# The last item's expert and stencil stage written out by itself in a four-stage software pipeline

### What does this kernel compute?

```python
# L2: one expert per item, erf GELU, layer norm over the row
h = gelu(einsum('bsh,bhi->bsi', x, Wi[expert_idx]) + bi_b, approximate=False)
r = einsum('bsi,bih->bsh', h, Wo[expert_idx]) + bo_b + x
f = (r - mean(r)) * rsqrt(var(r) + 1e-12) * g_b + be_b
# L3: one explicit time step; _grad, _grad2 are 3-point stencils, one-sided at the edges
Af = A_grid[None] * f[:, None]
Bf = B_grid[None] * f[:, None]
gradv_Af = _grad(Af[:, 0], 1) + _grad(Af[:, 1], 2)
gradvv_Bf = _grad2(Bf[:, 0], 1) + _grad2(Bf[:, 1], 2) + _grad(_grad(Bf[:, 2], 2), 1) + _grad(_grad(Bf[:, 2], 1), 2)
df = -gradv_Af + gradvv_Bf * 0.5
out = maximum(f + df * dt[:, None, None], 0.0)
```

### What was edited?

The pipeline runs one written-out body less (`STAGES - 2`), and each engine then runs a function of its own for the `last` stage of item 31. In it

- all four hidden parts of the expert go to banks of their own (G0, G2, G1, ST0), the wait for the previous item's result (`stencil_read`) now stands ahead of the first of them, and the second expert matmul goes to ST1 and ST2, one bank for each half of the rows, with both first halves of the sum ahead of the second halves;
- VectorE adds and takes statistics by half; it subtracts the mean and multiplies by gamma while GpSimd makes the reciprocal root, then multiplies by that and adds beta in one operation for each half;
- the products with the coefficients and the differences, GpSimd's before, are VectorE's;
- the stencil matmuls take f32 operands directly, 8 matmuls in place of 16, those of the second derivative first, and nothing is split;
- the result is read from two banks, one for each half of the rows.

The core of the diff (the two new semaphores and the calls at the end of each engine's program left out, and `edges` split in two functions with the same operations):

```diff
+        def tensor_end(pe):
+
+            pe.wait_ge(ex1_loaded, 16)
+            pe.wait_ge(x3T_ready, 1)
+            pe.wait_ge(stencil_read, 1)
+            for j, dst in enumerate((G[0], G[2], G[1], ST[0])):
+                hidden_part(pe, dst, w_ex1, x3T, j).then_inc(ex1_done, 1)
+            pe.wait_ge(ex_hidden_ready, 1)
+            pe.wait_ge(ex2_loaded, 16)
+            for r in range(CH):
+                output_part(pe, ST[1 + r], w_ex2, r, 0)
+            pe.wait_ge(ex_hidden_ready, 3)
+            for r in range(CH):
+                output_part(pe, ST[1 + r], w_ex2, r, 1).then_inc(ex2_done, 1)
+            for n, (ready, m, t) in enumerate(((end_second, secondT, prod[:, 2, :, :]), (end_first, firstT, diff[:, 0, :, :]))):
+                pe.wait_ge(ready, 1)
+                for r in range(CH):
+                    for k in range(CH):
+                        last = pe.matmul(end_rows[r], m[:, k, r * P:(r + 1) * P].bitcast(f32), t[:, k, :], start=n == 0 and k == 0, stop=n == 1 and k == CH - 1)
+            last.then_inc(stencil_done, 1)
+
+        def scalar_end(act):
+
+            act.wait_ge(x3T_done, 1)
+            act.activation(x3T[:, :, :], G[0][:, :, :], ACT.Copy).then_inc(x3T_ready, 1)
+            act.wait_ge(ex_cols_loaded, 16)
+            for j, src in enumerate((G[0], G[2], G[1], ST[0])):
+                act.wait_ge(ex1_done, j + 1)
+                last = gelu(act, src, ACT.Gelu, ex_cols, j)
+                if j:
+                    last.then_inc(ex_hidden_ready, 1)
+
+        def vector_end(dve, b):
+
+            dve.tensor_copy(dt[:, :], dt_all[:, bass.ds(b, 1)])
+            dve.wait_ge(x3_bias_ready, 1)
+            for r in range(CH):
+                dve.wait_ge(ex2_done, r + 1)
+                dve.tensor_tensor(out=y[:, r, :], in0=ST[1 + r][:, r, :], in1=x3_bias[:, r, :], op=ALU.add)
+                dve.drain()
+                dve.bn_stats(out=statB6[:, 2, r, :], in_=y[:, r, :])
+            dve.drain()
+            for r in range(CH):
+                dve.bn_aggr(out=statB2[:, 2, r, :], in_=statB6[:, 2, r, :])
+            dve.drain()
+            dve.tensor_scalar(varB[:, 2, :], statB2[:, 2, :, 1], 1e-12, None, ALU.add).then_inc(var5_ready, 1)
+            for r in range(CH):
+                dve.scalar_tensor_tensor(out=y[:, r, :], in0=y[:, r, :], scalar=statB2[:, 2, r, 0:1], in1=ex_rows[:, 1, :], op0=ALU.subtract, op1=ALU.mult)
+            dve.drain()
+            dve.wait_ge(rstd5_ready, 1)
+            for r in range(CH):
+                dve.scalar_tensor_tensor(out=f[:, r, :], in0=y[:, r, :], scalar=rstdB[:, 2, r:r + 1], in1=ex_rows[:, 2, :], op0=ALU.mult, op1=ALU.add)
+            dve.drain()
+            product(dve, 2, K_SECOND).then_inc(end_second, 1)
+            product(dve, 0, K_MIXED)
+            product(dve, 1, K_ROW)
+            edge_products(dve)
+            dve.drain()
+            dve.tensor_tensor(out=diff[:, 0, :, 1:DIM - 1], in0=prod[:, 0, :, 2:DIM], in1=prod[:, 0, :, 0:DIM - 2], op=ALU.subtract)
+            edge_sums(dve)
+            dve.drain()
+            dve.tensor_tensor(out=diff[:, 0, :, :], in0=diff[:, 0, :, :], in1=prod[:, 1, :, :], op=ALU.subtract).then_inc(end_first, 1)
+            for dst, k in ((gate, K_RIGHT), (half_w, K_LEFT), (h1, K_MIDDLE)):
+                dve.tensor_tensor(out=dst[:, :, :], in0=coef[:, k, :, :], in1=f[:, :, :], op=ALU.mult)
+            dve.drain()
+            dve.tensor_tensor(out=diff[:, 1, :, 1:DIM - 1], in0=gate[:, :, 2:DIM], in1=half_w[:, :, 0:DIM - 2], op=ALU.add)
+            dve.drain()
+            dve.tensor_tensor(out=diff[:, 1, :, :], in0=diff[:, 1, :, :], in1=h1[:, :, :], op=ALU.subtract)
+            dve.drain()
+            dve.scalar_tensor_tensor(out=field[:, :, :], in0=diff[:, 1, :, :], scalar=dt[:, 0:1], in1=f[:, :, :], op0=ALU.mult, op1=ALU.add)
+            dve.drain()
+            dve.wait_ge(stored, 16)
+            settle(dve, stored, 16)
+            dve.wait_ge(stencil_done, 1)
+            for r in range(CH):
+                dve.scalar_tensor_tensor(out=res[:, r, :], in0=end_rows[r], scalar=dt[:, 0:1], in1=field[:, r, :], op0=ALU.mult, op1=ALU.add)
+            dve.drain()
+            dve.tensor_scalar(res[:, :, :], res[:, :, :], 0.0, None, ALU.max).then_inc(res_ready, 1)
+
+        def pool_end(pool):
+
+            pool.wait_ge(ex_rows_loaded, 16)
+            pool.wait_ge(x3_for_bias, 1)
+            add_row(pool, x3_bias, x3, ex_rows[:, 0:1, :]).then_inc(x3_bias_ready, 1)
+            pool.wait_ge(var5_ready, 1)
+            rsqrt(pool, varB[:, 2, :], rstdB[:, 2, :], CH).then_inc(rstd5_ready, 1)
+
+        def sync_end(sp, b):
+
+            sp.wait_ge(res_ready, 1)
+            sp.dma_start(out[bass.ds(b, 1), :, :].rearrange("a (c p) n -> p (a c) n", p=P), res[:, :, :]).then_inc(stored, 16)
+
+        end_rows = [G[0][:, 0, :], G[1][:, 1, :]]
+
         def program(eng, body, after):
 
             def stages(i):
@@ -1201,7 +1305,7 @@
                     after[i]()
             with eng.Fori(STAGES, BATCHES) as i:
                 body(eng, i, *[i - s for s in range(1, STAGES)])
-            for i in range(BATCHES, BATCHES + STAGES - 1):
+            for i in range(BATCHES, BATCHES + STAGES - 2):
                 body(eng, *stages(i))
 
```

More of the change, by code:

```diff
@@ L151, in build_program @@
         consts_made, fold_ready, first_front_done, w_in_loaded = sem("consts_made"), sem("fold_ready"), sem("first_front_done"), sem("w_in_loaded")
+        end_first, end_second = sem("end_first"), sem("end_second")
         act1_ready, act2_ready, attnT_ready, bias_free0 = sem("act1_ready"), sem("act2_ready"), sem("attnT_ready"), sem("bias_free0")
@@ L383, in spread_inverse, with edge_products @@
             return last
-        def edges(dve):
+        def edge_products(dve):
             for a in range(2):
@@ L389, in edges, with edge_sums @@
                     lo = (DIM - 4) * side_
-                    dve.tensor_tensor(out=edge[:, a, :, side_, :], in0=f[:, :, lo:lo + 4], in1=edge_coef[:, a, :, side_, :], op=ALU.mult)
-            dve.drain()
+                    last = dve.tensor_tensor(out=edge[:, a, :, side_, :], in0=f[:, :, lo:lo + 4], in1=edge_coef[:, a, :, side_, :], op=ALU.mult)
+            return last
+        def edge_sums(dve):
             dst = diff[:, :, :, :].rearrange("p a c n -> p (a c) n")[:, :, 0:DIM:DIM - 1]
             return dve.tensor_reduce(out=dst, in_=edge[:, :, :, :, :].rearrange("p a c s j -> p (a c) s j"), axis=AX.X, op=ALU.add)
+        def edges(dve):
+            edge_products(dve)
+            dve.drain()
+            return edge_sums(dve)
         def rsqrt(pool, var, rstd, n):
@@ L1245, in _ @@
                 program(sp, sync_body, {0: late})
+                sync_end(sp, BATCHES - 1)
                 sp.wait_ge(stored, 16)
@@ L1267, in _ @@
                 program(pool, pool_body, {0: rows_here})
+                pool_end(pool)
             @block.vector
@@ L1373, in _ @@
                 program(dve, vector_body, {0: rows_here, 2: coefficients})
+                vector_end(dve, BATCHES - 1)
             @block.scalar
@@ L1392, in _ @@
                 program(act, scalar_body, {0: stencils})
+                scalar_end(act)
             @block.tensor
@@ L1451, in _ @@
                 program(pe, tensor_body, {0: front_weights, 1: late_weights})
+                tensor_end(pe)
 def columns(v):
```

### What did one profiled run look like?

The page is one execution under the profiler, slowest core; times in us unless marked ns, Lnnn a source line. Parts: engine busy times, 40 slices in busy tenths (PEclk is TensorE's granted clock), DMA queues, the critical chain, the costliest instruction groups (busy, mean ns, idle before and its releaser), DMA issues.

```text
span 2034.9 us, 42752 instructions
## 1 busy us (share of the span) xinstructions
PE 1929.8 (95%) x13120; PEld 1582.6 (78%) x13120; DVE 1420.9 (70%) x4523; ACT 1415.7 (70%) x3717; POOL 1461.3 (72%) x1194
## 2 busy tenths in 40 slices
PE   4899999999999999999999999999999999999985
PEld 3577888887888888888888778888788788888764
DVE  4777767776766876777777776777676787676542
ACT  1677676777777677777677767677767767777751
POOL 1658777777877778877777877777887777887763
PEclk9899999999999999999999999999999999999998
DMA  6333324343333343333333332433333334333230
GB/s 212 135 124 126 135 88 147 120 138 133 116 108 126 120 148 128 120 118 107 135 133 128 124 135 87 148 120 132 139 116 101 133 120 148 123 121 116 103 117 11
DMA packets 113031, 251.28 MB, mean 123 GB/s; under 512 B 19426, under 2 KB 83170, under 8 KB 96610
## 3 DMA queue, kind: packets, MB, share of 16 engines
q1 hardware_dynamic: 112850, 250.82, 35.9%
q10 hardware_dynamic: 144, 0.02, 0.0%
HBM read 242.42 MB, written 8.39 MB: 123 GB/s over the span
## 4 chain that ended last, share of the span: by engine, by line
POOL 40%; issue 30%; POOLq 26%; DVE 2%; PE 1%; DVEq 1%; ACT 0%
POOL bias L402 23%; POOL x_bias L408 4%; POOLq L1160 3%; POOL rstdB L397 3%; POOLq L1183 3%; POOL x L408 3%; POOL y L1132 3%; POOLq L1185 2%; POOLq L1187 2%; POOLq L1142 2%; POOLq L1144 2%; POOLq L1136 2%; POOL prod L405 2%; POOLq L1169 2%; POOLq L1140 2%
## 5 line engine op out<-in xcount | busy, mean ns | idle before, releaser
L402 POOL TENSOR_TENSOR bias<-mask_far,bias 128x512 f32<-128x512 f32 x512 | 693.6, 1373 | 26.5 <-POOLq L180 20.7
L297 ACT ACTIVATE probs<-probs,neg_max 128x256 f32<-128x256 f32 x1024 | 509.3, 499 | 230.3 <-DVE neg_max L360 227.9
L360 DVE CUSTOM_DVE_ANT_0 probs<-ST,bias 128x256 f32<-128x256 f32 x1024 | 382.7, 419 | 154.7 <-PE ST L244 148.1
L208 PE MATMUL ST<-ident,probs 128*128 128x128 f32 x2048 | 278.2, 274 | 2.1 <-ACT probs L297 2.1
L405 POOL TENSOR_TENSOR prod<-coef,y 128x512 f32<-128x512 f32 x192 | 252.5, 1315 | 28.6 <-issue 10.4
L208 PEld LDWEIGHTS ST<-ident,probs 128*128 128x128 f32 x2048 | 243.7, 142 | 33.0 <-ACT probs L297 4.4
L236 PE MATMUL G<-w_ff,hidden 128*128 128x256 f32 x1024 | 241.3, 385 | 0.0
L230 PE MATMUL G<-hT,w_ex 128*128 128x256 f32 x1024 | 236.6, 379 | 0.8 <-ACT hT L679 0.8
L230 PE MATMUL G<-hT,w_ff 128*128 128x256 f32 x1024 | 231.8, 385 | 5.5 <-ACT hT L290 1.1
L236 PE MATMUL G<-w_ex,hidden 128*128 128x256 f32 x1024 | 234.6, 382 | 0.0
L230 PEld LDWEIGHTS G<-hT,w_ff 128*128 128x128 f32 x1024 | 193.5, 191 | 38.8 <-ACT hT L290 13.3
(11 more groups left out here) (180 smaller groups left out, 3573.6 us busy)
## 6 DMA issues: line engine op xcount, KB each, us to landing
bias<-in_fside SPq DMA_DIRECT2D x128, 1024.0 KB, 4.8
w_ex<-in_L_cond_Wi SPq DMA_DIRECT2D x32, 1024.0 KB, 7.4
w_ex<-in_L_cond_Wo SPq DMA_DIRECT2D x32, 1024.0 KB, 9.1
ex_rows<-in_ex_rows SPq DMA_DIRECT2D x32, 384.0 KB, 4.4
xT<-in_xT SPq DMA_DIRECT2D x32, 256.0 KB, 2.8
x<-in_x SPq DMA_DIRECT2D x32, 256.0 KB, 2.7
out<-res SPq DMA_DIRECT2D x32, 256.0 KB, 2.2
mask_u<-in_mask SPq DMA_DIRECT2D x32, 64.0 KB, 1.8
```

The source lines that it names most:

```text
L208: last = pe.transpose(dst[:, c, r * P:(r + 1) * P], src[:, r, c * P:(c + 1) * P], ident[:, :])
L297: return act.activation(p, p, ACT.Exp, scale=-1.0, bias=neg_max[:, h % 2, r, h:h + 1], accum_out=denom[:, r, column(h):column(h) + 1])
L360: return dve.tensor_tensor_reduce(out=probs[:, h % RING, r, :], in0=ST[h % HEADS_PER_GROUP][:, r, :], in1=bias[:, h // HEADS_PER_GROUP % B ...
L402: return pool.tensor_tensor(out=t, in0=mask_far[:, :, :], in1=t, op=ALU.subtract)
```

### What were the times without the change?

| what | value |
|---|---|
| device time, median of 3 | 2038.17 us (2037.02 to 2039.58) |
| device time of the profiled execution | 2036.75 us |
| its span | 2034.9 us |
| PE busy | 1929.8 us (95%), 13120 instructions |
| DVE busy | 1420.9 us (70%), 4523 instructions |
| ACT busy | 1415.7 us (70%), 3717 instructions |
| POOL busy | 1461.3 us (72%), 1194 instructions |
| PE busy in the last of 40 slices of the span | 5 tenths |
| DVE, ACT, POOL busy in the last slice | 2, 1 and 3 tenths |

### What did the forecast say?

PE bounds the loop, but the last stage is a chain of lone engines. Start cost 0.45 us, then f near 2012.4, plus 4.2, 4.6 and 1.3 us on DVE: 9.9 us saved, 2028.5 us expected, between 2026.2 and 2031.5.

### What happened to the run time?

The kernel now needs 0.5% less time.

The changed kernel took 2028.74 us (2026.57 to 2029.13, median of 5 runs) against 2038.17 us before (2037.02 to 2039.58, 5 runs): a ratio of 0.995 with a 95% interval of 0.9936 to 0.9965, so 9.4 us or 0.5% less. The profiled execution took 2026.57 us, its span is 2024.7 us (before 2036.75 and 2034.9 us).

A forecast was written before the change was run, and what follows sets the result against it.

The forecast's parts named there:

- That the stage is not bound by PE: Last item's expert and stencil stage: engines work alone one after another, though PE bounds the loop; almost all POOL until 2025.3.
- The rate of a pass: Last item's products: a 128x512 product takes DVE 0.69 us with POOL idle, against 1.3 on POOL.
- the first derivative: On DVE after f in the last item: five passes of 0.69 us and the edges, 4.2 us.
- the other derivative and the field: On DVE after the first derivative: three products, an addition, a subtraction and the field, 4.6 us.
- Result and clipping: Last DVE work ahead of the store: 1.3 us, with DVE ending near 2022.5.
- The layer norm: Behind the last expert matmuls, which end near 2009.3: f is there near 2012.4, against 2015.24 before.
- addition, moments and variance of the second half: First part of the last layer norm: half an addition and half of the moments, with gaps, about 1.4 us.
- the power on GpSimd: Within the last layer norm: the power on POOL with its handovers, 0.81 us.
- scale and shift: End of the last layer norm: one DVE pass, about 0.85 us, replacing a normalise pass and two POOL passes.
- The moved wait: Start of the last stage: first expert matmuls wait for the previous item's result, costing about 0.45 us.
- PE would not be last: Final stencil: two f32 groups of 3.4 us each at half clock; PE ends near f + 7.7, DVE at f + 8.9.
- The feared counter-effect: Loop slows 0.35 us in each of 28 rounds as its program shifts, giving about 2038.5; same 0.04, slower 0.02.

### Why was the prediction right?

**The main cause.** At the end of the kernel the products and differences of the last item stood on GpSimd in one chain with everything behind them, and nothing else was left to run beside them. A 128x512 pass of this chain took GpSimd mostly 1.26 us, with some 0.15 us to the next; on VectorE such passes took 0.69 us and began 0.60 to 0.76 us apart. From the layer norm's result f to the end of the clipping it was 17.1 us before; with this work on VectorE, and without the split of the stencil operands, it is 9.6 us. The whole closing stretch, from the end of the last expert matmul to the end of the clipping, fell from 23.53 to 13.03 us, by 10.5 us. With the products and differences moved, the split and the layer norm being as before, it fell from 23.53 to 17.59 us; with them put back on GpSimd in the changed kernel it grew from 13.03 to 19.67 us. So they bring 5.9 to 6.6 of the 10.5 us. The timed difference is 9.4 us (2038.17 to 2028.74): 0.56 us go to a wait that the change moved ahead, and the rest lies within scatter.

**That the stage is not bound by PE, though PE is busy 95% of the span.** This held. The share is an average over 2000 us. In the last 26 us before, PE idled 18.3 us ahead of the final stencil, waiting for a chain of POOL, ACT and DVE operations. From the trace of the kernel before:

```profile
2020.94 4.33 POOL L405 TENSOR_TENSOR prod<-coef,y 128x512 f32<-128x512 f32 x3 [0.16 <-issue]
...
2026.66 1.54 POOL L405 TENSOR_TENSOR prod<-coef,y 128x512 f32<-128x512 f32 x1
...
2027.12 0.80 PE L283 MATMUL G<-first_parts,firstT 128*128 128x256 f32 x2 [18.29 <-DVE second_parts L1011]
...
2031.08 0.75 DVE L1056 SCALAR_TENSOR_TENSOR res<-G,dt,field 128x512 f32<-128x512 f32 x1 [0.44 <-PE G L283]
```

The prediction called the chain from the last expert matmul to 2025.3 us almost all GpSimd's. Of these 16.5 us VectorE's addition, statistics and normalise pass took 2.8 us; from 2012.58 on it is GpSimd's alone.

**The rate of a pass.** The sum used 0.69 us for a 128x512 product on VectorE with GpSimd idle, against 1.3 on GpSimd. The pass that it was read from is a subtraction of that shape and not a product; the price held all the same. After, each such pass took 0.68 to 0.69 us, and independent ones behind each other began 0.60 us apart. The Trainium skill, page VectorE: DVE Perf Modes, section on the TRN2 errata, has (N + 151) / 0.96 ns for an f32 `tensor_tensor` add, 691 ns at N = 512 elements; the trace agrees, with 0.69 us for products and subtractions too. From f on, the first derivative was put at 4.2 us and took 3.9 (2012.18 to 2016.09), the other derivative and the field at 4.6 and took 4.2 (to 2020.25), for the greater part because of that overlap of 0.09 us, four times in the first and three times in the second. Result and clipping were put at 1.3 us and took 1.57; reading the result in two passes takes 0.88 us, where one took 0.75 before.

**The layer norm.** The prediction had f complete 3.1 us behind the last expert matmul, and it was 3.39 us. The parts were: addition, moments and variance of the second half 1.53 us (put at 1.4), the power on GpSimd that makes the reciprocal root, with its handovers, 0.98 us (put at 0.81, as before; the power itself took 0.86 us in place of 0.70, while VectorE ran beside it), scale and shift 0.88 us (0.85). The kernel with the old layer norm took 3.35 us longer in the closing stretch. The halves and the fused form were not tried apart, so how the gain divides between them is open.

**Luck in the sum.** The mechanism was right, but the total is closer than its terms. For the closing stretch the prediction's terms add up to 13.2 us, and it took 13.03: the layer norm was 0.3 us too short, the two derivatives 0.3 and 0.4 us too long, result and clipping 0.3 us too short. Two small slips in its arithmetic do no harm: 2038.17 less 9.9 is 2028.3 and not 2028.5, and eight stencil instructions of 0.22 us at full clock, doubled for half clock, are 3.5 and not 3.4 us.

**The moved wait.** The first expert matmuls were to start 0.45 us late, as they now wait for the previous item's result. They started 0.56 us late: 2.96 us behind the last addition of the body before, where it was 2.40. With the wait moved behind the first hidden part it was 2.40 us again.

**PE would not be last.** The prediction had 3.4 us for a group of f32 stencil matmuls at half clock; it was 3.78 us where the whole group ran at 0.50, and 3.05 and 2.50 us in the changed kernel, where the granted clock was 0.79 on average between 2012.2 and 2020.3. All of it lay behind VectorE's passes: PE ended at 2018.64 and was read at 2020.43. The margin of 1.8 us is thin, and it depends on the clock: with only the wait moved, the first group ran wholly at 0.50 and the margin was 1.3 us. With three of the products on GpSimd beside VectorE, the second group started later and the result waited 1.47 us for PE.

**What the other parts brought.** Putting back the split of the stencil operands in the changed kernel cost 1.19 us, two VectorE passes of 0.60 us. Hidden parts in banks of their own brought nothing that can be seen: from the first expert matmul of the hidden layer to the first of the output layer it is 6.99 us before and 6.98 us after, as PE waited for no bank before either. The three parts put back one by one add up to 6.64 + 3.35 + 1.19 = 11.2 us, against 10.5 us in all. One reason is a gap between two GpSimd passes that was 0.3 us longer with the old layer norm than before. The other is that the split costs less in the old order. Taken step by step the sum closes. Before, f was complete 6.41 us behind the last expert matmul and the clipping ended 17.12 us later; with the new layer norm, no split, and the products still on GpSimd it is 3.39 and 16.28 us; in the changed kernel 3.39 and 9.64. That makes 3.02 us for the layer norm, 0.84 for what was left out between f and the clipping, and 6.64 for the products and differences, 10.50 in all.

Most of the 0.84 us is the split, and most of that is not PE's: in the old order its two passes on VectorE ran beside GpSimd, and without them three GpSimd products took 4.07 us in place of 4.33 and the last product 1.27 in place of 1.54. The result waited 0.44 us for PE before, and 0.19 us, for no PE, without the split. Copying `dt` early gave another 0.24 us; a longer first gap on GpSimd and the result read in two passes took 0.38 us back, and some 0.2 us are handovers.

**The feared counter-effect**, a loop slowed by 0.35 us in each of its 28 rounds through a shifted program, did not occur: the last addition of the body ahead of the changed code ended at 1991.8 us against 1992.4 before, within the 1.8 us by which the traces of unchanged bodies scatter.

### What carries over to other kernels?

In a software pipeline the last body runs without partners, so the split of work among engines that balances a full body need not be right there; here it was not. Look at the end of the pipeline for an engine that works alone and slowly, and give its operations to the faster one. Cost the moved work by passes of the same shape that ran while the neighbour engine was idle, and where they are independent by the distance of their starts (0.60 us here) and not by their durations (0.69). Keep an eye on which engine comes second; here PE was only 1.8 us behind VectorE.

### What did the runs show of the hardware?

In these traces GpSimd and VectorE do not merely slow each other on two-input operations from SBUF, they take turns. With the products and differences back on GpSimd, one of VectorE's four edge products, of 8 elements each, started 10 ns behind a GpSimd product and took about as long as that one (1.26 us). By their line, with durations in ns, least, median and most:

```profile
L391 DVE TENSOR_TENSOR edge<-y,edge_coef x128: 153/161/1274, 167.0 to 2014.3; 128x8 f32<-128x8 f32 x128
```

The median is 161 ns and the longest 1274 ns; the four took 1.50 us together, against 0.39 us in the changed kernel. With three products on each engine at once, GpSimd's rose from 1.26 to 1.73 us and VectorE's from 0.69 to 1.78 us, and both together took 5.2 us, where one after the other they would take 3 x 1.26 + 3 x 0.60 = 5.6 us: only 0.4 us of overlap. The Trainium skill, page SBUF — State Buffer, section Who interferes with whom, says that a VectorE instruction with two SBUF inputs contends with a GpSimd instruction that reads SBUF; its section SBUF: two separate sides calls the port pair that they share an exclusive lock, held for the whole instruction. The runs agree, with the numbers above. It is why moving all products to VectorE took 8.1 us from f to the end of the field, and leaving three of them on GpSimd took 9.6.

A second point: in the changed kernel with the old layer norm, or with the products on GpSimd, the gap between the first two of GpSimd's 128x512 passes was 0.44 us. In the kernel before it was 0.14 us. No run tells why.
